# Router bias: from a one-row matmul on TensorE to VectorE's copy of the logits

**Trace summary.** The page is one execution under the profiler, slowest core; times in us unless marked ns, Lnnn a source line. Parts: engine busy times, 40 slices in busy tenths (PEclk is TensorE's granted clock), DMA queues, the critical chain, the costliest instruction groups (busy, mean ns, idle before and its releaser), DMA issues.

```text
span 2270.2 us, 29653 instructions
## 1 busy us (share of the span) xinstructions
PE 1847.6 (81%) x8758; PEld 1084.0 (48%) x8851; DVE 1447.1 (64%) x2605; ACT 1112.5 (49%) x1612; POOL 314.3 (14%) x225
## 2 busy tenths in 40 slices
PE   7965799999999999996699999773988785639883
PEld 5641355555555555554456555532464544425552
DVE  4876688888888888881567776437575646211113
ACT  3545799999999999993111111131414140101113
POOL 0000000000000000000111211023132534322222
PEclk9986899999999999997799999986989797859997
DMA  4643212111121111114401010000010101023445
GB/s 128 174 141 93 95 61 64 63 61 63 64 65 60 63 62 58 59 48 122 125 10 47 9 55 28 18 20 0 19 56 10 66 17 54 25 93 86 101 97 163
DMA packets 183408, 150.00 MB, mean 66 GB/s; under 512 B 88186, under 2 KB 155122, under 8 KB 183351
## 3 DMA queue, kind: packets, MB, share of 16 engines
q1 hardware_dynamic: 174998, 140.67, 20.2%
q0 software_dynamic: 7680, 8.56, 2.0%
q10 hardware_dynamic: 672, 0.07, 0.0%
HBM read 94.95 MB, written 54.44 MB: 66 GB/s over the span
## 4 chain that ended last, share of the span: by engine, by line
PE 40%; issue 22%; DVE 18%; ACT 9%; POOL 5%; SPq 3%; DMA 1%; DVEq 1%; POOLq 0%; ACTq 0%
PE banks L1879 8%; PE banks L2195 5%; PE banks L1824 5%; PE banks L2054 4%; DVE arena L1339 4%; PE banks L1837 4%; ACT arena L955 3%; PE banks L1859 3%; DVE arena L1355 3%; PE banks L2201 2%; DVE arena L1404 2%; POOL x_by_expert L759 2%; ACT arena L934 1%; PE banks L1848 1%; PE banks L2130 1%
## 5 line engine op out<-in xcount | busy, mean ns | idle before, releaser
L1339 DVE SCALAR_TENSOR_TENSOR arena<-arena,banks 128x1024 f32<-128x1024 f32 x256 | 310.1, 1219 | 70.0 <-ACT arena L955 59.3
L1355 DVE CUSTOM_DVE_ANT_0 arena<-arena,banks 128x1024 f32<-128x1024 f32 x256 | 306.9, 1219 | 24.2 <-PE banks L1879 8.6
L969 ACT ACTIVATE arena<-arena 128x1024 f32<-128x1024 f32 x256 | 291.9, 1144 | 21.5 <-DVE arena L1355 19.7
L955 ACT ACTIVATE arena<-banks 128x1024 f32<-128x1024 f32 x256 | 261.5, 1027 | 50.8 <-PE banks L1859 37.4
L1824 PEld LDWEIGHTS banks<-arena 128*128 128x128 f32 x2048 | 231.9, 141 | 91.1 <-issue 64.3
L1824 PE MATMUL banks<-arena 128*128 128x128 f32 x2048 | 270.8, 275 | 3.5 <-ACT arena L934 1.3
L1879 PE MATMUL banks<-arena 128*128 128x512 bf16 x977 | 249.2, 384 | 27.4 <-DVE arena L1355 12.4
L2054 PE MATMUL banks<-arena 128*128 128x512 f32 x448 | 207.3, 624 | 28.4 <-DVE arena L1628 10.1
L934 ACT ACTIVATE arena<-banks 128x512 f32<-128x512 f32 x336 | 191.6, 600 | 12.5 <-PE banks L1824 12.5
L1859 PE MATMUL banks<-arena 128*128 128x512 bf16 x466 | 150.8, 399 | 49.3 <-DVE arena L1339 23.6
L1987 PE MATMUL banks<-arena 128*128 128x512 f32 x384 | 172.6, 600 | 3.4 <-ACT arena L1027 3.4
(11 more groups left out here) (227 smaller groups left out, 2684.1 us busy)
## 6 DMA issues: line engine op xcount, KB each, us to landing
arena<-in_L_attn_x SPq DMA_DIRECT2D x16, 512.0 KB, 5.0
arena<-q_planes SPq DMA_DIRECT2D x64, 128.0 KB
arena<-k_planes SPq DMA_DIRECT2D x64, 128.0 KB
q_planes<-arena SPq DMA_DIRECT2D x16, 384.0 KB, 2.9
k_planes<-arena SPq DMA_DIRECT2D x16, 384.0 KB, 4.3
arena<-q_planes SPq DMA_DIRECT2D x32, 192.0 KB
arena<-k_planes SPq DMA_DIRECT2D x32, 192.0 KB
arena<-fq_planes SPq DMA_DIRECT2D x96, 48.0 KB
```

Source lines behind the costliest of these rows:

```text
L955: act.activation(sn[u % 2], bank(2 * (u % 2), 2), ACT.Sin, scale=SIN_SCALE).then_inc(sin_made, 1)
L969: act.activation(logits[:, u, :], logits[:, u, :], ACT.Exp, scale=-1.0, bias=nmax[:, u:u + 1], accum_out=rsum[:, u:u + 1]).then_inc(exp_ma ...
L1339: dve.scalar_tensor_tensor(out=logits[:, u, :], in0=sn[u % 2], scalar=10.0, in1=bank(2 * (u % 2), 2), op0=ALU.add, op1=ALU.mult).then_inc( ...
L1355: dve.tensor_tensor_reduce(out=logits[:, u, :], in0=logits[:, u, :], in1=bank(2 * (u % 2), 2), scale=1.0, scalar=3.0e38, op0=ALU.add, op1= ...
```

**Old kernel.**

| what | value |
|---|---|
| time, median of 3 runs | 2274.33 us (2274.32 to 2274.57) |
| the profiled execution's own time | 2271.98 us |
| its span | 2270.2 us |
| TensorE busy (matmul) | 1847.6 us, 81% |
| VectorE busy | 1447.1 us, 64% |
| ScalarE busy | 1112.5 us, 49% |
| mean granted TensorE clock | 0.916 of full |
| chain that ended last | TensorE 40%, issue 22%, VectorE 18%, ScalarE 9% |

**Computes.**

```python
x_flat = x.reshape(N, D)                              # N = 4096 tokens, D = 256
router_logits = x_flat @ router_w.T + router_b        # [N, 8]
top_vals, top_ids = jax.lax.top_k(router_logits, TOP_K)   # TOP_K = 2
top_probs = jax.nn.softmax(top_vals, axis=-1)
...
for e in range(N_EXPERTS):
    tok, slot = jnp.nonzero(top_ids == e, size=CAPACITY, fill_value=(N, 0))
    ...
```

**Modification.** The one-row matmul per group leaves `logits_pe`, and the second of the two others now closes the sum. VectorE's copy becomes an addition of the bias, which is loaded to all 128 partitions and read there with a broadcast over the eight groups. The tile of ones and its memset go, and the two waits on that semaphore count one less.

```diff
-        ones4 = take(P)
...
-                             (rt_b[0:1], t["L1_ffn_router_b"].unsqueeze(0)),
+                             (rt_b, t["L1_ffn_router_b"].partition_broadcast(P)),
...
-            pool.memset(ones4, 1.0).then_inc(prep5, 1)
...
-                act.wait_ge(prep5, 3)
+                act.wait_ge(prep5, 2)
...
-                dve.tensor_copy(lg_all[:, bass.ds(ST * n, ST), :],
-                                bank(4)[:, 0:ST * E].rearrange("p (j e) -> p j e", e=E)).then_inc(dve_b, 1)
+                dve.tensor_tensor(lg_all[:, bass.ds(ST * n, ST), :], bank(4)[:, 0:ST * E].rearrange("p (j e) -> p j e", e=E),
+                                  rt_b.unsqueeze(1).to_broadcast([P, ST, E]), ALU.add).then_inc(dve_b, 1)
...
-            pe.wait_ge(prep5, 3)
+            pe.wait_ge(prep5, 2)
...
-                        pe.matmul(q, T_b[:, k, j * P:(j + 1) * P], rt_wT[:, k, :], start=(k == 0), stop=False)
-                    last = pe.matmul(q, ones4[0:1], rt_b[0:1], start=False, stop=True)
+                        last = pe.matmul(q, T_b[:, k, j * P:(j + 1) * P], rt_wT[:, k, :], start=(k == 0), stop=(k == KD - 1))
```

**After the run.** Faster: a run takes 0.89% less time than it did.

The changed kernel takes 2255.14 us (median of 4 runs, 2254.64 to 2255.61), against 2274.33 us; the ratio of the runs is 0.9911, with a 95% interval of 0.9894 to 0.9929. Its span in the profile is 2252.9 us against 2270.2 us, 17.3 us less. TensorE's busy time falls from 1847.6 to 1829.6 us, VectorE's stays at 1447.1 us.

What follows compares the result with a forecast made beforehand. VectorE's wait for the router's logits matmuls was taken as the path: some 14.5 us of removed pairs plus part of the clock gain, little added, gave 2274.3 - 15.3 = about 2259 us; likeliest 2259.5, range 2255 to 2265.

Steps and rivals of the forecast that it cites:

- The stretch lies on the path, so what leaves it comes off the end: Router's logits stage, four sequences: VectorE waits 52.5 us for TensorE's last logits matmuls, so time removed there shortens the kernel.
- The removed pairs are worth about 14.5 us: Logits matmuls: 32 two-pass pairs leave, 9.9 us all at full clock, 16.6 all slow, some 14.5 mixed.
- A pair costs its own 0.31 or 0.52 us, and the matmuls beside it keep their price: Logits groups: each removed pair saves 0.31 us at full clock or 0.52 us slow; no neighbour saving at unchanged clock counted.
- The other logits matmuls gain up to 0.7 us per sequence, because more of them run before the clock falls: Remaining logits matmuls: with the clock falling equally late, more groups take 0.61 instead of 0.95 us, up to 0.7 per sequence.
- The add and the load cost next to nothing: VectorE's 0.23 us copy becomes an add, a few hundredths more, four times; the 128-partition bias load comes long before use.
- A slower TensorE could let the low clock reach into the projections and eat the gain: Projections behind the logits: three stretches lose some 7 us each, time near 2281 us; chance of slower by over 0.2% 0.03.
- The sum: Whole kernel: 2274.3 - 15.3 = about 2259 us; with some possibly given back, likeliest 2259.5, range 2255 to 2265.

**Why the prediction was nearly right in mechanism and too small in size.**

The main cause: VectorE and everything behind it waited in each of four sequences for the last logits matmul, and 32 one-row f32 matmuls, eight in each sequence, stood ahead of that moment. Without them the four stretches from the first logits matmul to VectorE's read shrank from 41.85 to 23.23 us, and the kernel from 2274.33 to 2255.14 us. With the one-row matmuls (and the memset that fills their one row) put back and the add and the load of the change kept, the kernel took 2272.99 us, as long as before; with two per group, 2289.1 us. In the trace an f32 matmul is two passes; a pair is the two passes of one one-row matmul, and a group its pair and four passes over 128 rows.

- *The stretch lies on the path, so what leaves it comes off the end.* Right. With the one-row matmuls in two of the four sequences the kernel took 2263.15 us, between the two. With all of them put behind the signal on which VectorE waits, it took 2258.12 us, and VectorE's waits for the logits were 34.9 us, as in the changed kernel (35.6). So VectorE's wait was the path; TensorE's own extra 3.5 us per sequence had slack behind the signal.
- *The removed pairs are worth about 14.5 us.* Right as far as their own rows go: 14.95 us in the chain of before. The Trainium skill, "TensorE: Matmul & The Clock Gate", section "LDWEIGHTS (loading the stationary operand)", says that a load takes as long for 32 rows as for 128, since its columns set it; the traces here agree, for at the low clock a pass, load and matmul together, took 0.213 us in an unbroken run with one row as with 128.
- *A pair costs its own 0.31 or 0.52 us, and the matmuls beside it keep their price.* This is the step that failed: the forecast put the neighbours' share at nothing. The four 128-row passes of a group took 0.95 us at the low clock beside a pair and 0.85 us without one, and 0.54 and 0.45 us at the full clock: about 0.1 us in each of 32 groups, some 3 us. It is a price of going to the one-row matmul and back. Six passes with one pair took 1.47 us and eight with two pairs 1.90 us, each 0.19 us more than that many passes in an unbroken run, half of it in the neighbours' slots and half in the pair's own. With the eight one-row matmuls of a sequence put together behind the others, still on the path, VectorE's waits fell from 52.6 to 46.6 us. Whether the 128-row and one-row operands or the sum that they share in one bank makes the price is open, since that run also gave the one-row matmuls a bank of their own.
- *The other logits matmuls gain up to 0.7 us per sequence, because more of them run before the clock falls.* The sum came out, in part by luck. The forecast counted 0.8 us of it; 52 of the 128 other passes started at the full clock after the change and 44 before, some 0.8 us. But its condition, that the clock falls at the same moment after the start, held in the first sequence alone (2.8 us before and after): in the second it fell after 1.1 us instead of 1.9, in the third it was low from the start instead of falling after 2.0, in the fourth it fell after 1.8 instead of 1.5. The third lost what the first gained.
- *The add and the load cost next to nothing.* Right: the add took 0.225 us, as the copy did.
- *A slower TensorE could let the low clock reach into the projections and eat the gain.* It happened around the third sequence only. Ahead of its logits 16 transposes ran at the low clock, 3.69 instead of 1.98 us; behind them the next projections took 17.03 instead of 15.70 us, and VectorE then waited 30.06 instead of 28.73 us for the matmuls after these. In the two sequences before, the projections took 15.54 and 15.64 us against 15.70 and 15.44 us. So some 3 us were given back, and no more.
- *The sum.* The forecast was 2259.5 us, a saving of 14.8 us, and the time came out at the low edge of its range, 19.2 us under the median of before. Between the two profiled executions it is 17.3 us: 18.62 in the logits stretches, 2.7 lost in the stretches between them (3.4 around the third sequence, less 0.7 between the first and the second), 1.4 gained ahead of the first and behind the fourth. The forecast had 0.5 us given back. So most of what it lacked at the neighbours was lost again, and of the 4.4 us between forecast and time these steps explain about 1. The other 3.3 us, the 1.4 and the 1.9 between the profiled executions and the medians, have no shown cause. They are no larger than what moves ahead of the change: the first logits matmul starts between 1671.4 and 1676.2 us in the seven traces, with the same code before it but for one memset and one load, and the kernel before took 2268.0 to 2278.0 us in all its runs.

**What to carry to other kernels.**

A small matmul that stands between larger ones can cost more than its own record: here its slot, and what its neighbours lost by the change from one kind to the other. Take the price from a run without it, or from the neighbours' slots with and without it, and not from its own rows alone. A run with two of them beside a run with one prices the slot alone (0.43 us per group here, where the first cost 1.47 - 0.85 = 0.62). A bias that the next engine must copy out of PSUM (the matmuls' accumulation banks) anyway cost nothing in that copy here, 0.225 us with it and without, and that paid because that engine's wait for the last matmul was the path.

**What was not expected of the hardware.**

An f32 logits pass of 8 columns took as long with one row as with 128 (0.213 us each in an unbroken run at the low clock), and going to a one-row matmul and back took another 0.19 us per group, at the low clock and nearly so at the full one. The Trainium skill, "TensorEngine Tiling (Array Packing)", section "Key Properties", says that changing the tiling mode drains TensorE. The leftover in each group would fit that; whether a one-row matmul is such a change of mode, no run here shows.

The clock after the change was not the same from one sequence to the next: full for the first part of the first, second and fourth stretch (granted 0.82, 0.60, 0.67 over the whole) and low throughout in the third (0.50). The transposes ahead of the third had already run at the low clock, but so had those ahead of the fourth (3.69 us for both); there the clock was back at full before the logits began (granted 0.91 over the 1.95 us between). In all four TensorE sat idle for 1.97 us between transposes and logits. What decides the moment stays open.
